# Counts copied inside DRAM into chunk order, bias columns loaded in the first attention, and three x and result slots in the last layer

**Profile.** How to read it: one execution, slowest core, us unless ns; L and a number is a source line. 1 busy time by engine, 2 the same in 40 slices (tenths; PEclk the granted TensorE clock), 3 DMA queues, 4 the chain that set the end, 5 groups by cost and what they waited for, 6 DMA issues and landing times. The chain is left out here.

```text
span 3741.9 us, 54085 instructions
## 1 busy us (share of the span) xinstructions
PE 3231.3 (86%) x21337; PEld 3069.4 (82%) x21337; DVE 1709.5 (46%) x3362; ACT 1163.9 (31%) x2086; POOL 542.1 (14%) x695
## 2 busy tenths in 40 slices
PE   7856886788986789993979799999999999999898
PEld 7746875687985778882976489999999999999898
DVE  6767876753323876646767612222231212311212
ACT  3352332324434322233424312223332222312122
POOL 0001000011110631102420021111112111111110
PEclk9958887797997989995989899999999999999999
DMA  2221101131122121102132223232332313122322
GB/s 81 62 40 39 43 7 23 29 97 38 29 68 94 48 50 49 39 25 91 46 99 78 58 59 84 64 91 81 82 88 58 84 50 83 50 59 74 95 57 70
DMA packets 270476, 230.53 MB, mean 62 GB/s; under 512 B 97923, under 2 KB 257609, under 8 KB 270152
## 3 DMA queue, kind: packets, MB, share of 16 engines
q1 hardware_dynamic: 157202, 160.50, 15.4%
q10 hardware_dynamic: 112950, 65.63, 6.3%
HBM read 192.13 MB, written 33.96 MB: 60 GB/s over the span
## 5 line engine op out<-in xcount | busy, mean ns | idle before, releaser
L3277 PE MATMUL psum<-p_w_hi,h_lo 128*125 128x384 f32 (+1 forms) x1680 | 533.6, 318 | 45.3 <-POOL p_w_lo L3040 32.0
L3278 PE MATMUL psum<-p_w_lo,h_hi 128*125 128x384 f32 (+1 forms) x1680 | 531.3, 316 | 0.0
L3280 PE MATMUL psum<-p_w_hi,h_hi 128*125 128x384 f32 (+1 forms) x1680 | 530.8, 316 | 0.0
L3338 PE MATMUL psum<-p_c_st,p_v_lo 125*128 125x312 f32 (+1 forms) x1800 | 511.5, 310 | 15.7 <-ACT p_c_st L3099 15.7
L2401 PE MATMUL psum<-v,g_e 125*125 125x193 f32 (+4 forms) x2320 | 429.2, 345 | 93.3 <-DVE g_e L2201 93.2
L3338 PE MATMUL psum<-p_c_st,p_v_hi 125*128 125x312 f32 (+1 forms) x1800 | 508.9, 308 | 0.0
L2401 PEld LDWEIGHTS psum<-v,g_e 125*125 125x125 f32 x2320 | 387.5, 203 | 126.4 <-DVE g_e L2201 57.2
L3099 ACT CAST p_c_st<-p_c 125x624 fp32r<-125x624 uint16 (+2 forms) x450 | 286.3, 680 | 394.6 <-DMA p_c<-c_dram 215.7
L3181 DVE TENSOR_TENSOR p_v_lo<-psum,p_v_hi 125x384 fp32r<-125x384 f32 (+1 forms) x210 | 109.2, 520 | 549.6 <-ACT p_v_hi L3115 549.5
L3277 PEld LDWEIGHTS psum<-p_w_hi,h_lo 128*125 128x125 f32 x1680 | 316.1, 188 | 50.9 <-POOL p_w_lo L3040 29.7
L3338 PEld LDWEIGHTS psum<-p_c_st,p_v_lo 125*128 125x128 f32 x1800 | 338.6, 191 | 17.8 <-ACT p_c_st L3099 17.8
(11 more groups left out here) (308 smaller groups left out, 5740.0 us busy)
## 6 DMA issues: line engine op xcount, KB each, us to landing
p_c<-c_dram ACTq DMA_DIRECT2D x45, 761.7 KB
p_w_raw<-in_L_gnn_w_rel_dram SPq DMA_DIRECT2D x96, 192.0 KB
p_c<-c_dram ACTq DMA_DIRECT2D x30, 610.4 KB
p_c<-c_dram ACTq DMA_DIRECT2D x15, 766.6 KB
p_w_raw<-in_L_gnn_W_dram SPq DMA_DIRECT2D x84, 128.0 KB
c_dram<-counts SPq DMA_DIRECT2D x15, 610.4 KB
p_scale<-inv_dram SPq DMA_DIRECT2D x54, 156.0 KB, 5.2
p_xin<-x_dram SPq DMA_DIRECT2D x50, 125.0 KB
```

The costliest lines, as they stand in the source:

```text
L3277: pe.matmul(prod, lo[:, b, cols], w_hi[:, slot, :w], start=(b == 0), stop=False)
L3278: pe.matmul(prod, hi[:, b, cols], w_lo[:, slot, :w], start=False, stop=False)
L3280: ins = pe.matmul(prod, hi[:, b, cols], w_hi[:, slot, :w], start=False, stop=end)
L3338: return pe.matmul(ps[:, 2 + u % UB, :n], v[:, b, off:off + size], counts_at[:, :n], start=start, stop=stop, skip_group_check=True)
```

**Old kernel.**

| what | value |
|---|---|
| time, median of 3 runs | 3734.01 us |
| profiled execution's own time | 3743.74 us |
| its span | 3741.9 us |
| PE busy | 3231.3 us (86%) |
| PEld busy | 3069.4 us (82%) |
| DVE busy | 1709.5 us (46%) |
| ACT busy | 1163.9 us (31%) |
| POOL busy | 542.1 us (14%) |
| mean granted TensorE clock | 0.919 |
| DMA | 270476 packets, 230.53 MB, 62 GB/s |

**Reference program.**

```python
h = relu(layernorm(x)); x = x + two GAT layers and a product with Wu    # L0
h = relu(layernorm(x)); x = x + two GCN convolutions                     # L1
h = relu(layernorm(x)); x = x + two GAT layers with residuals            # L2
h = relu(layernorm(x)); x = x + L3(h)                                    # L3

def rgcn_conv(h, src, dst, edge_type, w_rel, w_root, bias):      # three times in L3
    xw = jnp.einsum('nd,rde->rne', h, w_rel)                     # 3 relations
    msg = xw[edge_type, src]
    count = segment_sum(onehot(edge_type), dst, num_nodes)
    inv = where(count > 0, 1.0 / maximum(count, 1.0), 0.0)
    agg = segment_sum(msg * inv[dst, edge_type][:, None], dst, num_nodes)
    return agg + h @ w_root + bias
```

**Modification.** Three things are changed.

1. While the first attention runs, 27 transfers from DRAM to DRAM write each relation's counts twice, in the chunk order of the first two sub-layers (`TURNED`) and of the last (`NATURAL`). ScalarE issues one in each step, behind the next step's exponential. The last convolution waits for all of them and loads chunks from the copies, where each partition's part of a chunk is contiguous.
2. The bias columns of the two convolutions are loaded into a kept tile by the first attention's SyncE queue, and no longer at the start of each convolution. The first job's remaining weights are loaded ahead of the bias rows and the first scale.
3. The last sub-layer has three slots (before: two) for x and for result rows. The x of the first three rows of a group is asked for ahead of the next weights, and the stores and the other x loads are issued behind those weights.

```diff
--- before.py
+++ after.py
@@ -51,6 +51,9 @@
 FULL = 256
 XS = 4
 
+TURNED = [(0, 312), (312, 312), (624, 312), (936, 314)]
+NATURAL = [(c, 2 * P) for c in range(0, N, 2 * P)]
+
 
 class Signals:
 
@@ -89,12 +92,32 @@
         self.type_of = sb("type_of", [128, 1], F32)
         self.low_row = sb("low_row", [128, 1], F32)
         self.low_three = sb("low_three", [128, 1], F32)
+        self.c_copies = [nc.dram_tensor(f"c_copy{copy}", (REL, P, NT * N), U16, kind="Internal").ap() for copy in range(2)]
         self.c_out = ctx.enter_context(nc.semaphore("c_out"))
+        self.c_copied = ctx.enter_context(nc.semaphore("c_copied"))
         self.inv_out = ctx.enter_context(nc.semaphore("inv_out"))
+        self.bias_cols = sb("bias_cols", [128, 3, 7], F32)
+        self.bias_cols_in = ctx.enter_context(nc.semaphore("bias_cols_in"))
         self.consts = ctx.enter_context(nc.semaphore("consts"))
         self.x_in = ctx.enter_context(nc.semaphore("x_in"))
         self.x_out = ctx.enter_context(nc.semaphore("x_out"))
         self.gain_in = ctx.enter_context(nc.semaphore("gain_in"))
+
+
+    def flat(self, r, part):
+
+        copy, c = part
+        at, n = (NATURAL, TURNED)[copy][c]
+        start = r * P * NT * N + P * NT * at
+        return self.c_copies[copy].rearrange("r p m -> (r p m)")[start:start + P * NT * n].rearrange("(p m) -> p m", p=P)
+
+    def chunked(self, r, part):
+
+        copy, c = part
+        return self.flat(r, part).rearrange("p (b n) -> p b n", n=(NATURAL, TURNED)[copy][c][1])
+
+
+COPIES = [(r, copy, c) for copy in range(2) for r in range(REL) for c in range(len((NATURAL, TURNED)[copy]))]
 
 
 def count_matrices(nc, k, src, dst, etype, x, x_rows, gain, gain_rows):
...
@@ -2065,6 +2088,9 @@
                         sp.dma_start(ahead_in[0][:, n], a.partition_broadcast(P)).then_inc(k.gain_in, 16)
                 if given:
                     read_wide(1)
+                for n, a in enumerate(columns):
+                    sp.dma_start(k.bias_cols[:, n, :a.shape[0] // 128], a.rearrange("(o p) -> p o", p=128),
+                                 allow_slow_non_contiguous=True).then_inc(k.bias_cols_in, 16)
                 if left < heads:
                     sp.wait_ge(cols_made, 2)
                     for dst, src in ((rows.s_dram, s_col), (rows.wide_dram, d_wide)):
@@ -2365,6 +2391,9 @@
                     p, b = divmod(m, NT)
                     if m + 1 < total:
                         exponential(m + 1)
+                    for r, copy, c in copies[m:m + 1]:
+                        at, width = (NATURAL, TURNED)[copy][c]
+                        act.dma_start(k.chunked(r, (copy, c)), k.c_dram[r][:, :, at:at + width]).then_inc(k.c_copied, 16)
                     if b == 0 and p:
                         take(p - 1)
                     for f in at_step[m - 1] if m else []:
@@ -2698,9 +2727,9 @@
             self.groups.append((at, w))
             at += w
         if self.natural:
-            self.chunks = [(c, min(2 * P, N - c)) for c in range(0, N, 2 * P)]
+            self.chunks = NATURAL
         else:
-            self.chunks = [(0, 312), (312, 312), (624, 312), (936, 314)]
+            self.chunks = TURNED
 
     def units(self, g, c):
 
...
@@ -2750,6 +2779,7 @@
     ob = max(layer.width // 128 for layer in layers if not layer.natural)
     last = layers[-1]
     UB, CS, PAIRS = 6, 7, NT // 2
+    XR = 2 if spare is None else 3
     with ExitStack() as ctx:
         signals = ctx.enter_context(Signals(nc))
 
@@ -2767,15 +2797,15 @@
         w_hi = sb("w_hi", [128, w_slots, cw], F32R)
         w_lo = sb("w_lo", [128, w_slots, cw], F32R)
         c_st = sb("c_st", [P, CS, 2, span], F32R)
-        c16 = sb("c16", [P, 2, NT, span], U16) if relations else None
+        c16 = sb("c16", [P, 2, NT * span], U16) if relations else None
         rest_all = sb("rest_all", [P, span], F32)
         rest = sb("rest", [P, span], F32R)
         scale = sb("scale", [128, 2, span], F32)
         tmp = sb("tmp", [128, 2, span], F32) if rooted else None
-        bias_cols = sb("bias_cols", [128, len(layers), ob], F32)
+        bias_cols = k.bias_cols[:, first_col:]
         bias_rows = sb("bias_rows", [P, last.width], F32)
-        xin = sb("xin", [P, 2, cw], F32) if spare is None else spare[0]
-        fin = sb("fin", [P, 2, cw], F32) if spare is None else spare[1]
+        xin = sb("xin", [P, XR, cw], F32) if spare is None else spare[0]
+        fin = sb("fin", [P, XR, cw], F32) if spare is None else spare[1]
         ewp = sb("ewp", [128, 2, cw], F32R) if ew_dram is not None else None
         assert top is None or nc.sbuf_base <= top
         type_i = acc[0:6, 0].bitcast(I32)
@@ -2798,11 +2828,10 @@
         hi_made = sem("hi_made")
         lo_made = sem("lo_made")
         scale_in = [sem(f"scale_in{n}") for n in range(2)]
-        bias_in = sem("bias_in")
         row_bias_in = sem("row_bias_in")
-        x_in = [sem(f"x_in{n}") for n in range(2)]
+        x_in = [sem(f"x_in{n}") for n in range(XR)]
         fin_made = sem("fin_made")
-        stored = [sem(f"stored{n}") for n in range(2)]
+        stored = [sem(f"stored{n}") for n in range(XR)]
         kept_in = sem("kept_in")
         keep_in = [sem(f"keep_in{n}") for n in range(3)]
         rest_all_made = sem("rest_all_made")
@@ -2859,6 +2888,13 @@
                     free_at[u] = (acc_made, counts["acc"])
                 acc_at[u] = last_acc[key] = counts["acc"]
 
+        def counts_of(s, b0, b1):
+
+            at, n = layers[s.layer].chunks[s.c]
+            if not relations:
+                return k.ctot[:, b0:b1, at:at + n]
+            return c16[:, s.chunk % 2, b0 * n:b1 * n].rearrange("p (b n) -> p b n", n=n)
+
         def last_of_layer(s):
             layer = layers[s.layer]
             return s.kind == "A" and s.g == len(layer.groups) - 1 and s.r == len(layer.rels) - 1
@@ -2951,40 +2987,56 @@
                     which = 1 + s.r if s.kind == "V" else 0
                     sp.dma_start(ewp[0:6, job % 2, :w].bitcast(F32), ew_dram[which, :, at:at + w]).then_inc(ew_in[job % 2], 16)
 
-                def rows_io(s):
+                def load_x(s, t):
 
                     layer = layers[s.layer]
+                    at, w = layer.groups[s.g]
+                    f = NT * s.g + t
+                    if f >= XR:
+                        sp.wait_ge(fin_made, f - XR + 1)
+                    sp.dma_start(xin[:, f % XR, :w],
+                                 layer.x.rearrange("(t p) f -> p t f", p=P)[:, t, at:at + w]).then_inc(x_in[f % XR], 16)
+
+                def keeping(s):
+                    return keep is not None and s.g == len(layers[s.layer].groups) - 1
+
+                def begin_rows(s):
+
+                    layer = layers[s.layer]
+                    if s.c:
+                        return
+                    if spare is not None and s.g == 0:
+                        sp.wait_ge(unit_done, next(q.unit for q in steps if q.layer == s.layer and q.kind != "V") + 1)
+                    if keep is not None and s.g == 0:
+                        sp.wait_ge(k.x_out, x_ready)
+                    if not keeping(s):
+                        for t in range(XR):
+                            load_x(s, t)
+                        return
                     at, w = layer.groups[s.g]
                     xs = layer.x.rearrange("(t p) f -> p t f", p=P)
                     outs = layer.out.rearrange("(t p) f -> p t f", p=P)
-                    if spare is not None and s.c == 0 and s.g == 0:
-                        sp.wait_ge(unit_done, next(q.unit for q in steps if q.layer == s.layer and q.kind != "V") + 1)
-                    if keep is not None and s.c == 0 and s.g == 0:
-                        sp.wait_ge(k.x_out, x_ready)
-                    if keep is not None and s.g == len(layer.groups) - 1:
-                        if s.c == 0:
-                            sp.wait_ge(v_done, NT * next(q.v + 1 for q in reversed(steps) if q.kind == "V"))
-                            for n, some in enumerate((slice(0, 2), slice(2, 6), slice(6, NT))):
-                                sp.dma_start(keep[:, some, at:], xs[:, some, at:]).then_inc(keep_in[n], 16)
-                            for n in range(2):
-                                sp.wait_ge(stored[n], 16 * NT * s.g // 2)
-                            sp.dma_start(keep[:, :, :at], outs[:, :, :at]).then_inc(kept_in, 16)
-                        for t, _, _ in layer.units(s.g, s.c):
-                            sp.wait_ge(fin_made, NT * s.g + t + 1)
-                            sp.dma_start(outs[:, t, at:], keep[:, t, at:]).then_inc(k.x_out, 16)
-                        return
+                    sp.wait_ge(v_done, NT * next(q.v + 1 for q in reversed(steps) if q.kind == "V"))
+                    for n, some in enumerate((slice(0, 2), slice(2, 6), slice(6, NT))):
+                        sp.dma_start(keep[:, some, at:], xs[:, some, at:]).then_inc(keep_in[n], 16)
```

(90 more changed lines are left out.)

**Effect.** Change in run time: +0.66%.

The changed kernel took 3758.3 us (median of 5 runs, 3756.09 to 3760.84) against 3734.0 us before (median of 5, from 3727.7 to 3736.0 but for one of 9084.4, which the interval leaves out): ratio 1.0066, 95% interval 1.0054 to 1.0078. That is 24 us slower, where 83 us had been forecast.

What follows compares the result with a forecast made beforehand. The prediction took TensorE to bound the last convolution and VectorE the first attention's step; 133 us lost in the attention less 50 us gained in the convolution gave 83 us slower, about 3817 us, range 3680 to 3880 us.

Steps and rivals of the forecast that it cites:

- Gain from contiguous count loads: Last convolution: 125 long runs per count load instead of 1250 short remove nearly all PE waits for staged counts, about 38 us.
- 12 us more from x slots, weights ahead of stores, and no bias loads: Last convolution: these edits take perhaps half of PE's 21.7 us wait for split weights, about 12 us gained.
- the forecast 50 us: Last convolution, which ends the program: total gain of about 38 + 12 us from shorter count and weight waits.
- Issues close to one another block ScalarE: First attention: each copy's issue on ScalarE's queue waits for an earlier copy's drain, some 8.3 us; chance about two in three.
- The step becomes as long as a drain, 133 us lost: First attention: exponentials stand behind copies on ScalarE, so 25 steps grow from 2.97 to 8.3 us, 133 us lost.
- The prediction's step of 2.97 us: First attention: one step bound by VectorE at 1.516 + 1.455 us, with ScalarE busy for 1.34 us of it.

**Why the direction was right, the size wrong and the reason for the loss the wrong one.**

The cause of the measured slowdown is this: 27 transfers from DRAM to DRAM, put into the first attention, run on the DMA engines beside the transfers by which that attention sends its own score rows to DRAM and back (from 386 to 402 us the copies' queue took 61.6% of the 16 engines and SyncE's 11.2%). The rows come late, and VectorE, the busiest engine of the stage (145.6 of 170 us before, PE 144.2), stands. The attention grew from 170.4 to 240.1 us. Without the copies it took 177.4 us and the kernel 3734.6 us; with the copies made but not used, 255.3 and 3812.2 us: 78 us is their price. Against the kernel before, each timed beside it, the kernel without the copies is 5.4 us faster, the one with unused copies 72.2 us slower and the changed kernel 24.3 us slower. So the use of the copies gives back about 48 us, nearly all in the last convolution, and the other edits 5 us; together they don't pay for the 78.

- **Gain from contiguous count loads: right in kind and near in size.** The prediction took 38 us off PE's waits for staged counts. They went from 38.5 to 1.6 us, and the last convolution from 1604.8 to 1564.2 us. With the copies made and not used it stayed at 1609.7 us, so the gain comes with the contiguous loads; whether they bring it without the three x slots wasn't tried. The waits don't make the whole gain: PE's busy time there also fell, from 1539.9 to 1527.3 us for the same 9766 matmuls.
- **12 us more from x slots, weights ahead of stores, and no bias loads: wrong for the last convolution.** The wait for split weights (each weight is made into a high and a low half) fell only from 21.7 to 17.2 us, and a new wait of 9.7 us for `v_lo`, the low half of h @ W, appeared. The kernel without copies had all of these edits and took 1608.3 us there. In the stage with the GCN convolution, where the prediction did not look, all six traces with these edits took 628 to 636 us where the kernel before took 646.8 (633.0 in the changed kernel, 14 us less). PE's waits for `v_lo` in it fell from 12.3 to 0.5 us. Which of the edits does this wasn't tried. That the whole gain came near the forecast 50 us, 41 in one place and 14 in another, is in part luck.
- **"Issues close to one another block ScalarE": true, and not the cause.** The copies' issues took 4.55 us at the median and up to 13.7 us, where 8.3 us each had been assumed, 122.5 us in all. But VectorE waited only 15.6 us for exponentials. Issued by GpSimd, off ScalarE's queue, the copies cost no less: attention 262.1 us, total 3780.8 us. In 125 long runs, which issue in 0.67 us, they cost still more: 272.2 us. What the held queue would cost if the rows were on time no run shows.
- **"The step becomes as long as a drain, 133 us lost": the step that failed.** It took the wait behind a blocked ScalarE for the loss. That wait grew by 15.2 us. The prediction's step of 2.97 us counted two VectorE instructions and left out the row maxima that VectorE makes between them, and its waits: 40 steps took 170.4 us, 4.3 us each, so a held exponential had more slack than assumed. And the sum had no term for the attention's own transfers. That term is most of the loss: at the first step of the second, third and fourth head VectorE waited 60.3 us for rows, where it had waited 5.5 us. With the blocking taken away by the GpSimd queue the forecast would have been a faster kernel, and it was slower; so the right direction is luck as far as the reason goes.
- **The mechanism, as far as shown.** The row stores are single 4-byte elements, and the next instruction of SyncE's queue waits for them to land. In the kernel before it went 8.7 us after the issue of the store of two heads' rows ended (381.2 to 389.9 us), after the change 33.6 us (388.9 to 422.5). From the store of one later row to its load it took 6.1 to 6.3 us before, 6.8 to 7.1 us without the copies, 11.6 to 18.4 us after the change, and 13.3 to 21.0 us with the copies unused. With long runs a window of 16 us shows 398 copy packets beside 398 row packets. With the short runs of the change itself it is 3512 beside 1618, and with flat copies, which land in 7.1 us at the median, 156 beside 2898. By what order the DMA engines take the packets of the two queues no run shows.
- **Not only bytes.** Laid out flat, as 80 runs in place of 125, the same bytes cost 35 us of attention and not 95 (212.2 and 272.2 against 177.4). With 125 runs the copies kept 30.9% of the 16 engines busy (386 to 402 us), or 4.9 engines' worth, and in the flat layout 77.3% (380 to 396 us), or 12.4. A copy took 130 packets for 125 runs and 32 in the flat layout, of which 5 and 16 are of 4 bytes. The copies as the change makes them, 125 x 10 short runs, took 1260 packets each for 1250 runs, 10 of them of 4 bytes, and 61.6% of the engines from 386 to 402 us, or 9.9 engines' worth. What in a layout sets the share no run shows. Nor is a larger share enough to make the copies cheap: issued by GpSimd they took 100.7% of the 16 engines by the profile from 386 to 402 us, and the attention took 262.1 us, 85 above the kernel without copies. The share wasn't varied with the packets left as they are, so why the flat copies cost less stays open.
- **7 us of the loss are not the copies'.** Without them the attention still took 177.4 us against 170.4. The bias columns, 4-byte loads too, hold SyncE's queue for 11.9 us ahead of the attention's row stores. VectorE's wait for the second head's row was 5.7 us where it was 0.5, which this can explain; at the third and fourth head it was 3.9 and 4.0 us where it was 2.5 each, behind row trips 0.9 to 1.0 us longer, and that stays open. Moving the bias loads alone wasn't tried.

The forecast was 133 us lost and 50 gained, +83 us; the traces have +70 in the attention, -41 in the last convolution and -14 in the GCN convolution with -3 between, +12 in all, and the medians +24.

**What to carry to other kernels.**

Before a bulk transfer is hidden under a stage, list that stage's own round trips through DRAM, above all those of single elements, and check what waits for their landing: engine idle time is not DMA idle time (from 408 to 440 us of the changed kernel VectorE was busy for 1.5 us and the DMA engines for a share of 0.62). A transfer that never blocks its issuer can cost more than one that does (272.2 us of attention against 255.3); that the block also holds the traffic back is a likely reason, and not shown. Look at how a transfer is cut: 125 long runs cost 95 us of attention here, and the same bytes as flat copies, laid out as 80 runs, 35 us.

**What was not expected of the hardware.**

- Fewer, longer runs for the same 18.75 MB made the stage slower, not faster: 272.2 us with 125 runs of 5000 to 6280 bytes, against 255.3 us with 1250 of 500 to 628. The short ones reached a DMA share of 0.6, the long ones stood at 0.3, and from 386 to 402 us the core's transfers moved about as much, 110 GB/s in the changed kernel and 121 with long runs. Longer packets needn't make it worse: flat copies in packets of 39 to 49 KB took 212.2 us.
- A store of 2500 single elements (two heads' rows) took 50.7 us to issue beside long copy packets, where it had taken 18.5 us behind the row loads of the kernel before (from 362.8 to 381.1 us SyncE's queue moved 1.63 MB and took 35.9% of the 16 engines).
- The same code gave an attention of 240.1 us in one trace (copies used later) and 255.3 us in another (not used). The whole kernels differ by 48 us, of which the last convolution has 45.5, so the typical attentions may lie closer than these two; the causes weren't separated.
